# A patch-spectrum block on one core: one inverse product per strip, with the odd part turned in SBUF

## What was changed

The strip that the odd part of the taps makes is turned (sine and cosine rows exchanged) in SBUF, and then added to ZP, where before a second product did both. For this the frequencies are put in another order, cosines in the lower 64 partitions and sines in the upper, and the sign goes into the constants. ScalarE copies the two halves of ZQ crosswise to a new tile TURNED (`swap`), GpSimd adds it to ZP (`zsum`), and `back` has one product per strip. The three filter products of `setup` become one of 288 columns, and the four `shift` steps become two, each for two images. The GELU table of ScalarE is asked for in a step of its own. Seven loads move from ScalarE's queue to SyncE's, behind XT and ahead of X. The number of unread products at the start stays five. All four orders of steps are new.

```diff
@@ orders: PE_ORDER from filter.0.0 on, ACT_ORDER and DVE_ORDER from the same stage on, POOL_ORDER
-    filter.0.0 mix.3 group.2 spec.1.1 fold.1 second.3 filter.0.1 fold.2 filter.1.0 filter.2.0 filter.1.1
-    group.3 filter.2.1 back.1.0 edge.1.0 back.2.0 fold.3 edge.1.1 back.1.1 edge.2.0 filter.3.0 base.1.0
-    back.2.1 edge.2.1 base.1.1 filter.3.1 final.1 edge.3.0 back.3.0 edge.3.1 base.2.0 back.3.1 base.2.1
-    final.2 base.0.0 base.3.0 base.3.1 base.0.1 final.3 final.0
+    attend.2 spec.0.0 mix.2 group.1 softmax.3 fold.0 second.2 filter.0.0 group.2 spec.2.0 fold.1
+    filter.0.1 attend.3 filter.1.0 mix.3 fold.2 filter.1.1 edge.1.0 second.3 filter.2.0 edge.1.1 group.3
+    back.1.0 filter.2.1 back.1.1 edge.2.0 fold.3 edge.2.1 base.1.0 filter.3.0 filter.3.1 back.2.0
+    base.1.1 back.2.1 edge.3.0 final.1 edge.3.1 back.3.0 base.2.0 back.3.1 base.2.1 final.2 base.0.0
+    base.3.0 base.3.1 base.0.1 final.3 final.0
...
+    softmax.3 weigh.1 fold.1 q1.3 spec.2.0 weigh.2 fold.2 swap.1.0 edge.1.0 aas.3 swap.1.1 table.0
+    edge.1.1 weigh.3 swap.2.0 fold.3 edge.2.0 swap.2.1 edge.2.1 gelu.1.0 gelu.1.1 swap.3.0 swap.3.1
+    edge.3.0 final.1.0 final.1.1 edge.3.1 gelu.2.0 gelu.2.1 final.2.0 final.2.1 gelu.3.0 gelu.3.1
+    final.3.0 final.3.1 final.0.0 final.0.1
...
+    group.1 second.2 attend.3 filter.0.0 group.2 filter.0.1 filter.1.0 mix.3 filter.1.1 second.3
+    filter.2.0 group.3 filter.2.1 cols.1 rows.1 filter.3.0 gate.1.0 filter.3.1 gate.1.1 cols.2 rows.2
+    gate.2.0 gate.2.1 rows.3 cols.3 gate.3.0 gate.3.1
...
+    var.0 var.1 var.2 var.3 logits.0 logits.1 logits.2 spread.0 logits.3 group.0 group.1 group.2 zsum.1.0
+    zsum.1.1 group.3 cdiff.1 rdiff.1 zsum.2.0 cdiff.2 zsum.2.1 zsum.3.0 rdiff.2 zsum.3.1 cdiff.3 rdiff.3
@@ SyncE; the seven loads (mask, mix, late, edge, back, out, spread) are gone from ScalarE
-            sp.wait_ge(spread_in, 16)
+            sp.dma_start(CST[:, K_MASK:K_SEL], consts[:, K_MASK:K_SEL]).then_inc(mask_in, 16)
...
+            sp.dma_start(ATS[C:128, :], late[0:128 - C, L_OUT:L_OUT + C]).then_inc(spread_in, 16)
             for b in range(B):
                 sp.dma_start(X[0:C, b, :], x[b]).then_inc(x_in[b], 16)
@@ GpSimd
+                elif step[0] == "zsum":
+                    h = step[2]
+                    of = slice(STRIPS * h, STRIPS * (h + 1))
+                    pool.wait_ge(swap_set, 2 * through(SWAP_STEPS, ("swap", b, h)))
+                    ins = nc.gpsimd.tensor_tensor(ZP[:, b - 1, of], ZP[:, b - 1, of], TURNED[:, b - 1, of], ALU.add)
@@ ScalarE
+                elif step[0] == "swap":
+                    of = slice(STRIPS * step[2], STRIPS * (step[2] + 1))
+                    act.wait_ge(v_free, max(through(Z_STEPS, ("filter", i, step[2])) for i in (SPREAD, b)))
+                    nc.scalar.activation(TURNED[0:FREQ, b - 1, of], ZQ[FREQ:2 * FREQ, b - 1, of], ACT.Copy).then_inc(swap_set, 1)
+                    nc.scalar.activation(TURNED[FREQ:2 * FREQ, b - 1, of], ZQ[0:FREQ, b - 1, of], ACT.Copy).then_inc(swap_set, 1)
...
-                    act.wait_ge(shift_sum, b + 1)
-                    nc.scalar.activation(WA[C:C1, b, :], ps[C:C1, 2 * C:4 * C], ACT.Copy).then_inc(wa_set, 1)
-                    nc.scalar.activation(WVU[:, b, C:C1], ps[0:C, P_U:P_U + 1], ACT.Copy).then_inc(u_set, 1)
+                    act.wait_ge(shift_sum, b // 2 + 1)
+                    for n in range(2):
+                        at = GELU_AT + 32 * n
+                        nc.scalar.activation(WA[C:C1, b + n, :], ps[at:at + 1, 2 * C:4 * C], ACT.Copy).then_inc(wa_set, 1)
+                    nc.scalar.activation(WVU[:, b:b + 2, C:C1], ps[0:C, P_U:P_U + 2].unsqueeze(2), ACT.Copy).then_inc(u_set, 1)
...
+                elif step[0] == "table":
+                    nc.scalar.activation(WARM[:, 2:3], POWER[0:1, 0:1], ACT.Gelu)
@@ TensorE
-                    pe.wait_ge(v_free, max(through(Z_STEPS, ("filter", i, h)) for i in ((SPREAD, 1, b) if b == 2 else (SPREAD, b))))
+                    pe.wait_ge(pool_done, through(POOL_ORDER, ("zsum", b, h)))
+                    if b == 2:
+                        pe.wait_ge(v_free, through(Z_STEPS, ("filter", 1, h)))
...
-                        mm(rows[:, s], ZP[:, b - 1, STRIPS * h + s, :], CST[:, K_BACK:K_BACK + 2 * FREQ], stop=False)
-                        ins = mm(rows[:, s], ZQ[:, b - 1, STRIPS * h + s, :], CST[:, K_TURN:K_TURN + 2 * FREQ], start=False)
+                        ins = mm(rows[:, s], ZP[:, b - 1, STRIPS * h + s, :], CST[:, K_BACK:K_BACK + 2 * FREQ])
...
-                    pe.wait_ge(shift_set, b + 1)
-                    pe.wait_ge(negmean_set, b + 1)
+                    pe.wait_ge(shift_set, b + 2)
+                    pe.wait_ge(negmean_set, b + 2)
...
-                    mm(ps[C:C1, 2 * C:4 * C], col(b, SHIFT), WTS[0:C, W_QK:W_QK + 2 * C])
-                    mm(ps[0:C, P_U:P_U + 1], WTS[0:C, W_VT:W_VT + C], col(b, SHIFT)).then_inc(shift_sum, 1)
+                    mm(ps[GELU_AT:C1, 2 * C:4 * C], SHIFT[:, b // 2, :], WTS[0:C, W_QK:W_QK + 2 * C])
+                    mm(ps[0:C, P_U:P_U + 2], WTS[0:C, W_VT:W_VT + C], SHIFT[:, b // 2, 0::32]).then_inc(shift_sum, 1)
...
-                    mm(VB[0][:, 0:C], CST[0:P * (P // 2 + 1), K_SEL:K_SEL + 2 * FREQ],
-                       LATE[0:P * (P // 2 + 1), L_FILTER:L_FILTER + C])
-                    mm(VB[0][:, C:2 * C], CST[0:TAPS, K_COS:K_COS + 2 * FREQ], LATE[0:TAPS, L_TAPS:L_TAPS + C])
-                    mm(VB[0][:, 2 * C:3 * C], CST[0:TAPS, K_SIN:K_SIN + 2 * FREQ],
-                       LATE[0:TAPS, L_TAPS:L_TAPS + C]).then_inc(filter_sum, 1)
+                    mm(VB[0][:, 0:3 * C], CST[0:R_SETUP, K_SEL:K_SEL + 2 * FREQ], LATE[0:R_SETUP, 0:3 * C]).then_inc(filter_sum, 1)
```

More of the change, by code:

```diff
@@ L97, in both_patches, with cosines_first @@
     return out
-def turned(waves, back):
+def cosines_first():
     own, pairs = frequencies()
[L103 to L108, removed]
+    first = len(own) // 2
+    return np.array([FREQ * p + n for part in range(2) for p in range(2) for n in [
+        *range(first * part, first * (part + 1)), *range(len(own) + part, FREQ, 2)]])
 def border(waves, back):
@@ L129, in shifts @@
     angle = np.array([[2 * math.pi * (ky * (t // 3 - 1) + kx * (t % 3 - 1)) / P for ky, kx in keys] for t in range(TAPS)])
-    return np.tile(np.cos(angle), 2), np.tile(np.sin(angle), 2)
+    sign = np.array([0] * len(own) + [-1, 1] * len(pairs))
+    return np.tile(np.cos(angle), 2), np.tile(sign * np.sin(angle), 2)
 def filter_selection():
@@ L148 @@
 K_SEL = K_MASK + C
-K_COS, K_SIN, K_EDGE = K_SEL + 2 * FREQ, K_SEL + 4 * FREQ, K_SEL + 6 * FREQ
+K_EDGE = K_SEL + 2 * FREQ
 K_BACK = K_EDGE + BORDER
-K_TURN = K_BACK + 2 * FREQ
-K_ALL = K_TURN + 2 * FREQ
+K_ALL = K_BACK + 2 * FREQ
 W_QK, W_VT, W_BIAS, W_TEMP = 0, 2 * C, 3 * C, 3 * C + 1
@@ L158 @@
 W_ROWS = 112
-L_FILTER, L_TAPS, L_DW = 0, C, 2 * C
+R_FILTER = P * (P // 2 + 1)
+R_SETUP = R_FILTER + 2 * TAPS
+L_FILTER, L_DW = 0, 3 * C
 L_OUT = L_DW + GROUPS * TAPS
@@ L168, in constants @@
     waves, back = basis()
+    order = cosines_first()
     out = np.zeros((128, K_ALL), np.float32)
@@ L173, in constants @@
     out[:C, K_MASK:K_MASK + C] = MASKED * (1 - np.kron(np.eye(HEADS), np.ones((HD, HD))))
[L174 to L179, removed]
+    out[:, K_DFT:K_DFT + 2 * FREQ] = both_patches(waves)[:, order]
+    out[:, K_BACK:K_BACK + 2 * FREQ] = both_patches((waves * back).T)[order]
+    out[:, K_EDGE:K_EDGE + BORDER] = border(waves, back)[order]
+    out[:R_SETUP, K_SEL:K_SEL + 2 * FREQ] = np.concatenate([filter_selection(), *shifts()])[:, order]
     return out
@@ L211 @@
-    group.3 filter.2.1 back.1.0 edge.1.0 back.2.0 fold.3 edge.1.1 back.1.1 edge.2.0 filter.3.0 base.1.0
-    back.2.1 edge.2.1 base.1.1 filter.3.1 final.1 edge.3.0 back.3.0 edge.3.1 base.2.0 back.3.1 base.2.1
-    final.2 base.0.0 base.3.0 base.3.1 base.0.1 final.3 final.0
+    spec.0.1 gram.0 gram.1 stats.0 gram.2 stats.1 gram.3 stats.2 shift.0 stats.3 spec.2.1 project.0
+    project.1 spec.1.0 logits.0 shift.2 logits.1 spec.3.1 softmax.0 project.2 setup.0 softmax.1 project.3
+    logits.2 spec.1.1 attend.0 logits.3 mix.0 attend.1 softmax.2 second.0 mix.1 spec.3.0 group.0 second.1
@@ L214 @@
+    attend.2 spec.0.0 mix.2 group.1 softmax.3 fold.0 second.2 filter.0.0 group.2 spec.2.0 fold.1
[3 more added lines that the diff above has]
+    base.3.0 base.3.1 base.0.1 final.3 final.0
 """)
 ACT_ORDER = steps("""
-    spec.0.0 shift.0 shift.1 tk.0 tk.1 shift.2 kl.0 shift.3 tk.2 spec.3.0 softmax.0 kl.1 tk.3 kl.2 q1.0
@@ L217 @@
[L217 to L220, removed]
+    spec.0.1 shift.0 spec.2.1 tk.0 tk.1 shift.2 kl.0 spec.1.0 kl.1 tk.2 softmax.0 spec.3.1 tk.3 softmax.1
@@ L221 @@
+    q1.0 kl.2 q1.1 spec.1.1 aas.0 softmax.2 spec.3.0 aas.1 q1.2 kl.3 weigh.0 spec.0.0 fold.0 aas.2
+    softmax.3 weigh.1 fold.1 q1.3 spec.2.0 weigh.2 fold.2 swap.1.0 edge.1.0 aas.3 swap.1.1 table.0
```

(78 more changed lines are left out.)

2 lines of the change are left out of this document (removed).

## The program it belongs to

```python
x = x + _L0_conv_ref(_gn(x), qkv_w, proj_w, proj_b, temperature)
x = x + _L1_conv_ref(_gn(x), fft_filter, w_in, w_dw, w_out)

# _L0: attention between channels, 8 heads
qkv = einsum('bchw,oc->bohw', x, qkv_w); q, k = l2norm(q), l2norm(k)
attn = softmax(einsum('bndt,bnet->bnde', q, k) * temperature)
out = proj_w @ (attn @ v) + proj_b

# _L1: a filter in the spectrum of 8x8 patches, a 3x3 depthwise convolution, a gate
t = einsum('bchw,oc->bohw', x, w_in)
t = irfft2(rfft2(patches(t)) * fft_filter)
t = depthwise_conv3x3(t, w_dw, padding='SAME')
x1, x2 = split(t)
out = einsum('bchw,oc->bohw', gelu(x1) * x2, w_out)
```

## Baseline

| | before |
|---|---|
| device time, median of two runs | 72.74 us (72.39 to 73.09) |
| the profiled execution's own time | 72.34 us |
| its span in the profile | 70.3 us |
| TensorE matmul busy | 63.6 us, 90%, 488 records |
| VectorE busy | 41.0 us, 58% |
| ScalarE busy | 26.7 us, 38% |
| GpSimd busy | 14.4 us, 20% |
| granted TensorE clock | 0.998 of full speed |

### One profiled run, no edit

One profiled execution on the slowest core, in us unless ns is written; L12 is line 12 of the kernel. 1 busy time (PEld: TensorE's weight loads), 2 busy tenths in 40 slices (PEclk: granted clock), 3 DMA queues, 4 the chain that ended last, 5 costly groups with the idle time before them and its releaser, 6 DMA issues.

```text
span 70.3 us, 1442 instructions
## 1 busy us (share of the span) xinstructions
PE 63.6 (90%) x488; PEld 53.2 (76%) x488; DVE 41.0 (58%) x158; ACT 26.7 (38%) x77; POOL 14.4 (20%) x32
## 2 busy tenths in 40 slices
PE   4999699999999999999999999999999999998400
PEld 4897699695998999999999999888769791323000
DVE  0002055882575796598999701899699659862000
ACT  0003700344748757743000421646009620760930
POOL 2050029053324111430000308000700062000000
PEclk9999999999999999999999999999999999999999
DMA  0899980599800000000000000000000710070192
GB/s 0 242 350 328 337 248 31 117 294 259 221 19 0 0 0 5 9 0 0 0 0 9 0 0 0 0 0 0 19 19 0 226 26 19 10 218 0 49 305 93
DMA packets 3511, 6.06 MB, mean 86 GB/s; under 512 B 656, under 2 KB 1904, under 8 KB 3504
## 3 DMA queue, kind: packets, MB, share of 16 engines
q1 hardware_dynamic: 2192, 4.87, 23.4%
q10 hardware_dynamic: 1312, 1.11, 5.7%
HBM read 4.27 MB, written 1.57 MB: 83 GB/s over the span
## 4 chain that ended last, share of the span: by engine, by line
PE 73%; DMA 8%; DVE 6%; ACT 2%; issue 2%; ACTq 1%; SPq 1%; DVEq 1%
PE CH L711 23%; PE AB L711 19%; PE CV L711 19%; PE VB L711 12%; DMA XT<-in_xT 8%; DVE AB L699 3%; DVE AB L682 2%; ACTq L272 1%; ACT X L526 1%; DVEq L272 1%; DVE GT L705 1%; ACT GE L562 1%; SPq L413 1%; SPq L412 1%; DVEq L697 0%
## 5 line engine op out<-in xcount | busy, mean ns | idle before, releaser
L711 PE MATMUL AB<-CST,XT 128*97 128x128 f32 x64 | 8.4, 273 | 0.0
L711 PEld LDWEIGHTS AB<-CST,XT 128*97 128x97 f32 x64 | 7.3, 164 | 0.0
L514 ACT ACTIVATE RR<-CH 128x128 f32<-128x128 f32 x6 | 1.7, 278 | 14.5 <-PE CH L711 14.5
L711 PEld LDWEIGHTS CH<-CST,ZA 128*128 128x128 f32 x48 | 5.8, 192 | 0.8 <-issue 0.8
L711 PE MATMUL AB<-CST,ZP 128*128 128x128 f32 x32 | 6.3, 278 | 0.0
L711 PE MATMUL CH<-CST,ZA 128*128 128x80 f32 x48 | 6.2, 273 | 0.0
L711 PE MATMUL AB<-CST,ZQ 128*128 128x128 f32 x32 | 6.2, 274 | 0.0
L711 PE MATMUL CV<-X,AT 96*96 96x512 f32 x12 | 6.0, 598 | 0.0
L526 ACT ACTIVATE X<-CV,ST 96x512 f32<-96x512 f32 x6 | 3.8, 680 | 5.4 <-PE CV L711 5.4
L699 DVE SCALAR_TENSOR_TENSOR AB<-CD,LATE,AB 128x128 f32<-128x128 f32 x12 | 3.4, 350 | 3.8 <-PE AB L711 3.6
L711 PEld LDWEIGHTS AB<-CST,ZP 128*128 128x128 f32 x32 | 4.9, 192 | 0.5 <-issue 0.5
(11 more groups left out here) (153 smaller groups left out, 137.4 us busy)
## 6 DMA issues: line engine op xcount, KB each, us to landing
X<-in_x SPq DMA_DIRECT2D x4, 384.0 KB, 5.4
out<-X SPq DMA_DIRECT2D x8, 192.0 KB, 2.3
XT<-in_xT SPq DMA_DIRECT2D x3, 388.0 KB, 6.9
XT<-in_xT SPq DMA_DIRECT2D x2, 194.0 KB, 3.1
CST<-in_consts ACTq DMA_DIRECT2D x1, 232.0 KB, 7.8
WTS<-in_weights ACTq DMA_DIRECT2D x1, 168.0 KB, 7.5
CST<-in_consts ACTq DMA_DIRECT2D x1, 128.0 KB, 7.5
X<-GT SPq DMA_DIRECT2D x4, 32.0 KB, 1.9
```

Source lines behind the costliest of these rows:

```text
L514: nc.scalar.activation(RR[:, b - 1, 1 + 4 * h:5 + 4 * h, :].rearrange("c k (s i) -> c k s i", i=P), pieces[:, 0:4, :, 0:P], ACT.Copy).then ...
L711: return nc.tensor.matmul(o, lhsT, rhs, start=start, stop=stop)
```

## Forecast, written ahead of the run

TensorE was taken to bound the kernel nearly everywhere, before a serial tail that keeps its length. 72.74 us less 7.0 us of TensorE work plus 2.4 us of stalls gave about 68.1 us, range 66.2 to 71.0.

## Timing with the edit

Run time went down by 5.2%.

| | before | after |
|---|---|---|
| device time, median | 72.53 us (10 runs) | 68.68 us (11 runs) |
| ratio, 95% interval | | 0.9479 (0.9427 to 0.9531) |
| the profiled execution's own time | 72.34 us | 68.68 us |
| its span in the profile | 70.3 us | 66.9 us |
| matmul records | 488 | 428 |

The range on record was 66.2 to 71.0 us, the likeliest case 68.1 us.

A forecast was written before the change was run, and what follows sets the result against it.

The forecast's parts named there:

- the likeliest case: Whole kernel: 72.74 us less 7.0 us of TensorE work plus 2.4 us of stalls, about 68.1 us.
- 5.4 us of inverse products: Six half-image inverse steps on TensorE: one product per strip, each step 0.90 us in place of 1.80 us.
- 0.6 us of set-up: Filter set-up on TensorE: three products of 96 columns, 1.00 us, become one of 288, about 0.4 us.
- 1.0 us of shift products: Shift steps on TensorE: two of four pairs of products go, about 1.0 us at 0.33 us a product.
- 2.4 us come back as stalls: Whole kernel: waits not hidden, from VectorE's work and the shift of image 0, take back 2.4 us.
- The hand-over: Each inverse step waits about 2.5 us behind its filter step, for ScalarE copies and a GpSimd addition; mostly hidden.
- The feared case: Last two images' four inverse steps: TensorE lacks other work, 10 us exposed, about 75.7 us; slower was given 0.06.
- VectorE's 26.49 us of work: Second stretch: this work is not hidden when the stretch shrinks from 34 to about 28.6 us.
- the loads and the start: Start of the kernel: the new order of the loads was counted as nothing, either way.
- The hold that the forecast did name here: First stretch: the shift of image 0 now waits for image 1, not hidden; part of the 2.4 us.

## Afterwards

### Why the prediction was right, and which terms were not

The forecast was 68.1 us, within 66.2 to 71.0; measured were 68.68 us, 3.85 us less than before. It said that 7.0 us of TensorE work leave the path (5.4 us of inverse products, 0.6 us of set-up, 1.0 us of shift products), and that 2.4 us come back as stalls. The direction, the size and the main cause were right; the split of what was saved and what came back was not.

**The main cause.** The time fell because each strip has one inverse product in place of two, on the engine that bounded the stretch. With the turning undone alone, and the rest of the change kept, the kernel took 73.24 us, 0.44% more than before, against 5.2% less for the whole change: the single product is worth about 4.1 us, give or take half a microsecond. The forecast had 0.90 us for an inverse step of one product; the chain of waits shows 0.92 and 0.89 us, where it was 1.80 us. So 5.4 us left TensorE, and 1.3 us of them came back by these ratios. The profiles, from the first filter step to the last taps, give 30.12 and 25.54 us, so 4.6 us gained and 0.8 us come back.

**The hand-over was hidden, as forecast.** The odd part now goes from VectorE over two ScalarE copies (0.63 us each, 0.54 were expected) and a GpSimd addition (1.27 us, 1.2 expected) before TensorE may start. With copies and additions left out the kernel took 68.65 us against 68.68 us; the ratios, 0.9406 and 0.9479, have overlapping intervals, and their middles leave a cost of about half a microsecond open; from the first filter step to the last taps the profiles differ by 0.2 us (25.31, 25.54). The feared case, 10 us exposed at four inverse steps, didn't come: TensorE had filter, edge and base steps to do meanwhile.

**VectorE comes last in the second stretch now, by 0.4 us.** The forecast named VectorE's 26.49 us of work as what would not be hidden, and by the trace that is where the 0.8 to 1.3 us went. Before, it waited 3.59 us for TensorE at its first taps and 0.92 us at its last; after, it goes from 41.72 to 54.65 us with a stop of 0.66 us for a GELU and two of 0.2 us between its passes of taps (11.77 us busy of 12.90 by the windows). But until 40.32 us it still stood for TensorE (0.78 us), and TensorE is busy for all of the 12.90 us behind that; its last inverse step ends 0.4 us before VectorE comes to the last taps, and so does GpSimd's last border difference. Work taken from VectorE alone could therefore gain little more than 0.4 us there; that is read from the trace, and no run tried it.

**The first stretch: the step that failed.** The forecast counted 1.6 us for the merged set-up and shift products and nothing for the loads and the start. The sizes were rough. The set-up took 0.68 us where 0.4 were expected, so it saved 0.3 us of its 1.00, not 0.6. Four shift products at the forecast's 0.33 us are 1.3 us, not the 1.0 that it wrote; by the timelines the four pairs took 2.5 us and the two that are left take 1.4 us, 1.1 us less. So about 1.4 us of products did leave, and none of it was seen in the time: the first filter step came at 29.11 us, before at 28.60 us. In two other kernels with the changed start it came at 28.28 us (turning undone) and 29.43 us (turning left out), so the loss itself is no surer than half a microsecond, but the gain is absent from their average too (28.9 us).

The runs showed two holds in its place. First, the load of the value weights moved behind the input's loads; GpSimd, which works through its list in order, waited for it, and the first variance power started at 12.61 us, 1.66 us after its input; before, it had started at 11.17 us, 0.95 us after its input. Second, the new order begins with a transform that needs the second half of image 0. TensorE stood idle 0.75 us behind the unread products at the start, and then ran at about half its pace until nearly 9 us: 8 records of the transform took 2.02 us, later 1.04 to 1.09 us. With two more unread products and the copy of the weights behind the powers the first filter step came at 27.02 us, 1.6 us ahead of the kernel before, and the kernel took 66.59 us, ratio 0.923 (0.9121 to 0.9338).

One hold removed alone left the other. With only the two unread products added, the profile had the faster pace before 6 us, but the first power still stood behind the copy until 12.98 us and TensorE stood 1.48 us for the shift; the four runs spread from 67.12 to 71.11 us, too far for a ratio. With only the copy moved, the profile had the slower pace until 11 us and the power at 12.11 us; the ratio, from the three faster of six runs, was 0.9327 (0.9265 to 0.9388), while the median of all six, 68.47 us, was only 0.2 us below the changed kernel's. So the share of each hold stays open, and only their sum is shown. The hold that the forecast did name here, the shift of image 0 that now waits for image 1, is in the trace too: TensorE stood 0.57 us for it at 14.09 us, behind the late powers, and not at all once both edits were in.

**What the forecast left out: the orders as a condition.** It treated the new orders as a help to hide waits and gave them no term. With the product left out in the old order the kernel took 70.86 us, 1.9 us less than before and not 4.1 us; and the new order with both products made the part from the first filter step to the last taps 0.7 us longer (30.12 against 29.46 us). In the old order with one product the first taps still waited 2.76 us, for the borders of image 1: their second edge step shares a PSUM bank with a filter step of image 2 that VectorE reads out late. It moved only from 43.64 to 42.77 us. The new order does both edge steps of image 1 ahead of that filter step, and the taps start at 41.72 us. That the bank and not the queue holds the edge step was seen when the step was moved ahead of the one before it in the old order: it still waited 1.18 us for VectorE's last read of the bank, and the time did not fall (70.93 to 73.16 us, against 70.86 us). How much of the remaining 2.2 us between the two orders this bank explains was not run by itself.

The sum, by the profiles: in the second stretch 5.4 us of products less 0.8 us of stalls less 0.7 us for the new order (0.2 us of it a product of the attention that now stands behind the first filter step), 3.9 us gained; in the first 1.6 us of products (the 1.4 us and these 0.2 us) less 2.1 us of waits and slower pace, 0.5 us lost; nothing in the tail. The 0.8 and the 2.1 us are what is left over in each stretch, not measured one by one. That is the 3.4 us between the two spans (70.3 and 66.9 us). The medians of ten and eleven runs lie 3.85 us apart, which is within what the first stretch varies between profiles of the same start. The forecast came close partly by luck: its lump of 2.4 us for stalls stood in for about 3 us, most of it ahead of the first filter step, where it had counted only a gain.

### What to carry to other kernels

Work taken from the bounding engine counts only as far as the next engine's fixed list can move up: ask at which step that engine now waits, and follow the PSUM banks as well as the queues. When loads are reordered, look at every engine that waits for one early in its list; a copy whose first product comes 12 us later (24.1 us here) can hold a power that everybody needs. And give a turned or added operand to idle engines when the bound engine has two or three other steps to do meanwhile: here a hand-over of 2.5 us (two copies of 0.63 us and an addition of 1.27 us) cost half a microsecond or less. When a first stretch varies from run to run, compare two profiles from a common step on: behind the first filter step four kernels agreed to 0.02 us, while that step itself came between 27.02 and 31.12 us.

### What the hardware showed that was not expected

The same product has two paces at the start, while the profile's granted clock reads 1.00 in all these slices. Windows of the changed kernel:

```profile
7.00:8.00 1.00, 1.00 (x8) 1.00 (x8) 0.00 (x0) 0.00 (x0) 0.00 (x0) 1.00 1.04 370
...
9.00:10.00 1.00, 1.00 (x14) 1.00 (x13) 0.50 (x3) 0.00 (x0) 0.00 (x0) 1.00 1.24 249
```

TensorE is busy throughout in both, with 8 and 14 records. The eight records of the transform step took 2.02 us after an idle gap of 0.75 us, 1.74 us with that gap filled, 1.04 us in the kernel before, where they came second, and 1.09 us late in the changed kernel. The Trainium skill, "TensorE: Matmul & The Clock Gate", Part 1, names two levels of TensorE's clock, 1.2 GHz when idle and 2.4 GHz when busy. The factor of nearly two agrees with that; the granted clock in this profile's rows, 1.00 and so the upper level throughout, does not show it. The row can show the lower level: in the profile with two more unread products alone it fell to 0.50 from about 15.6 to 19 us, after TensorE had stood 1.48 us. There 8 records of the same product took 1.82 us.

The moment of the change differs between runs of nearly the same start. By the records in each microsecond it came at about 5 us in the kernel before, and at 7 us and between 6 and 7 us in the two kernels with one product in the old order, whose start is the same code. With the new start it came at 8 us with the turning undone, at 9 us in the changed kernel and with the turning left out, and at 11 us with the copy moved, each behind a gap of 0.74 to 1.02 us; with the gap filled it came between 5 and 6 us in both kernels. The gap and the late change go together in these profiles; no run tells the gap from the rest of the new start. With the same start code the first filter step came at 28.28, 29.11 and 29.43 us, so differences of half a microsecond between two profiles' first stretches are not to be put down to a change. The filled gap and the moved copy are judged together, by the runs with both edits (66.37 to 67.29 us), whose range lies wholly below the changed kernel's lowest run, 68.06 us.
